# Between the feed-forwards: another order of the items, the last tile turned in the score bank, prefix tiles turned by two engines in turn

### Which function is being tuned?

```python
x = x + 0.5 * _L0_ffn_ref(_layernorm(x), w_gate, w_up, w_down)      # FP4 rounding of x, h and weights
x = x + _L0_attn_ref(_layernorm(x), ...)
x = x + 0.5 * _L0_ffn_ref(_layernorm(x), w_gate, w_up, w_down)

def _L0_attn_ref(x, ...):
    x = x + _mamba2(_layernorm(x, ln1_w, ln1_b), ...)
    x = x + _mlp(_layernorm(x, ln2_w, ln2_b), ...)                  # 256 -> 1024, gelu, 1024 -> 256
    return x

def _mamba2(x, ...):
    zxbcdt = x @ in_proj_w.T                                        # 256 -> 512 (z) + 640 (xBC) + 8 (dt)
    dt = softplus(dt_raw + dt_bias)
    xBC = silu(causal_conv4(xBC) + conv_b)                          # xs 512, B 64, C 64
    h = exp(dt * A) * h + (dt * xs) outer B                         # for each token; y = h . C
    y = (y + D_param * xs) * silu(z)
    return rmsnorm(y, norm_w) @ out_proj_w.T
```

### Which lines change?

The plan between first_ffn 2 and the scan is written anew. Three weight pieces instead of two are rounded in each of the items k = 2 to 5, pieces 12 and 13 in k = 8 and 14 and 15 after the last split, where they were behind the first front; the low parts 8 to 11 now stand ahead of k = 8. The last own tile is turned in the score bank (both halves of it in one bank, so the affine pass and the subtraction wait for both). The ten products of pre_sums become four that accumulate over column ranges of one bank. The prefix tiles 1 and 3 are turned by ScalarE and GpSimd, and 0 and 2 by VectorE, instead of the first two and the last two. The roots of the residual tiles (once_root) go ahead of the own convolution. For the last tile of the first feed-forward ScalarE's steps h_high and h_magnitude, and the gate's silu and h_rest_high, change places. The last hunks only carry PRE_EARLY over to turned_by_act for the engines.

```diff
@@ -729,7 +729,7 @@
                 x_low()
             else:
 
-                if k == end:
+                if base == 0 and not within(k + 2):
                     h_high()
                     h_magnitude()
                 else:
@@ -750,9 +750,13 @@
             if starting and i < base or within(k + 2) and not starting:
                 h_magnitude()
             others(3)
-            h_rest_high()
+            last_of_first = base == 0 and k == end - 1
+            if not last_of_first:
+                h_rest_high()
             if within(k) and k != LAST and not (base > 0 and i == base - 1):
                 gate_silu_act(act, k, before(k - 2))
+            if last_of_first:
+                h_rest_high()
             if starting and i == base:
                 h_magnitude()
             if within(k + 3):
@@ -1059,7 +1063,10 @@
 
         def m_turned(b):
 
-            return ip[0:2] if b == 0 else (yx, seg[0])
+            return ip[0:2] if b == 0 else (yx, seg[0]) if b == 1 else (sc[:, 0:GT], sc[:, 0:GT])
+
+        def turned_columns(b, kt):
+            return columns(b) if b < 2 else slice(kt * P, (kt + 1) * P)
 
         def columns(b):
             return slice(BATCHES[b][1] * P, BATCHES[b][2] * P)
@@ -1070,10 +1077,10 @@
             pe.wait_ge(m_xn_ready, b + 1)
 
             if b > 1:
-                pe.wait_ge(m_xlo_ready, b * KD)
+                pe.wait_ge(dt_used, PREFIX + 1)
             for kt in range(KD):
                 for t in batch(b)[1]:
-                    m = pe.transpose(m_turned(b)[kt][:, tile(t)], normed(b, t)[:, kt * P:(kt + 1) * P], ident[:, :])
+                    m = pe.transpose(m_turned(b)[kt][:, tile(t if b < 2 else kt)], normed(b, t)[:, kt * P:(kt + 1) * P], ident[:, :])
                 m.then_inc(m_xt_ready, 1)
 
         def m_affine_act(act, b):
@@ -1082,21 +1089,22 @@
                 act.activation(minus_ln1[:, :], ln1_wc[:, :], ACT.Copy, scale=-1.0).then_inc(minus_ready, 1)
                 act.wait_ge(minus_ready, 1)
             for kt in range(KD):
-                act.wait_ge(m_xt_ready, b * KD + kt + 1)
-                act.activation(m_turned(b)[kt][:, columns(b)], m_turned(b)[kt][:, columns(b)], ACT.Identity,
+                act.wait_ge(m_xt_ready, b * KD + (kt + 1 if b < 2 else KD))
+                bank = m_turned(b)[kt][:, turned_columns(b, kt)]
+                act.activation(bank, bank, ACT.Identity,
                                scale=minus_ln1[:, kt:kt + 1], bias=ln1_bc[:, kt:kt + 1]).then_inc(m_xa_ready, 1)
 
         def m_split_act(act, b):
             for kt in range(KD):
                 act.wait_ge(m_xa_ready, b * KD + kt + 1)
-                act.activation(m_xT_hi[BATCHES[b][0]][:, kt, columns(b)], m_turned(b)[kt][:, columns(b)], ACT.Copy)\
+                act.activation(m_xT_hi[BATCHES[b][0]][:, kt, columns(b)], m_turned(b)[kt][:, turned_columns(b, kt)], ACT.Copy)\
                    .then_inc(m_xhi_ready, 1)
 
         def m_split_dve(dve, b):
             g = BATCHES[b][0]
             for kt in range(KD):
-                dve.wait_ge(m_xhi_ready, b * KD + kt + 1)
-                dve.tensor_tensor(m_xT_lo[g][:, kt, columns(b)], m_turned(b)[kt][:, columns(b)],
+                dve.wait_ge(m_xhi_ready, b * KD + (kt + 1 if b < 2 else KD))
+                dve.tensor_tensor(m_xT_lo[g][:, kt, columns(b)], m_turned(b)[kt][:, turned_columns(b, kt)],
                                   m_xT_hi[g][:, kt, columns(b)].bitcast(F32), ALU.subtract).then_inc(m_xlo_ready, 1)
 
         def used_bank(g, n):
@@ -1286,11 +1294,9 @@
 
             pe.wait_ge(dt_ready, PREFIX + 1)
             pe.wait_ge(masks_ready, 5)
-            for t in range(GROUP):
-                for later in range(t, GROUP):
-                    m = pe.matmul(sc[:, t * NH:(t + 1) * NH], (after if later == t else ones)[:, :],
-                                  da[:, PREFIX, later * NH:(later + 1) * NH], start=(later == t),
-                                  stop=(later == GROUP - 1))
+            for back in range(GROUP):
+                m = pe.matmul(sc[:, 0:(GROUP - back) * NH], (ones if back else after)[:, :], da[:, PREFIX, back * NH:GROUP * NH],
+                              start=(back == 0), stop=(back == GROUP - 1), skip_group_check=True)
             m.then_inc(pre_sum_ready, 1)
 
         def pre_sums_act(act):
@@ -1303,17 +1309,16 @@
 
         def pre_turn_pe(pe, t):
             pe.wait_ge(xs_ready, PREFIX * CT + CT)
-            if t > PRE_EARLY:
-                pe.wait_ge(pre_dtx_late, t - PRE_EARLY)
-            elif t > 0:
-                pe.wait_ge(pre_x_ready, t)
+            if t > 0:
+                pe.wait_ge(pre_x_ready if turned_by_act(t - 1) else pre_dtx_late, (t - 1) // 2 + 1)
             for ct in range(DT):
                 pe.transpose(tr[:, tile(ct)], xs_prefix[:, ct, tile(t)], ident[:, :])
             pe.wait_ge(pre_exp_ready, 1)
             pe.transpose(sc[:, P:P + NS], xs_prefix[0:NS, CT - 1, tile(t)], ident[0:NS, 0:NS]).then_inc(pre_t_ready, 1)
 
 
-        PRE_EARLY = 2
+        def turned_by_act(t):
+            return t % 2 == 1
 
         def pre_turn_act(act, t):
             act.wait_ge(pre_t_ready, t + 1)
@@ -1321,14 +1326,13 @@
             act.activation(pre_dtx[t], tr, ACT.Copy).then_inc(pre_x_ready, 1)
 
         def pre_turn_pool(pool, t):
-            if t == 0:
-                pool.wait_ge(pre_scale_ready, 1)
-            pool.wait_ge(pre_x_ready, t + 1)
+            pool.wait_ge(pre_scale_ready, 1)
+            pool.wait_ge(pre_x_ready, t // 2 + 1)
             pool.tensor_tensor(heads(pre_dtx[t]), heads(pre_dtx[t]), spread(after_sum[:, t * NH:(t + 1) * NH], HD),
                                ALU.mult).then_inc(pre_dtx_ready, 1)
 
         def pre_turn_dve(dve, t):
-            if t == PRE_EARLY:
+            if t == 0:
                 dve.wait_ge(pre_scale_ready, 1)
             dve.wait_ge(pre_t_ready, t + 1)
             dve.tensor_copy(pre_bt[:, t, :], sc[:, P:P + NS]).then_inc(pre_bt_ready, 1)
@@ -1337,10 +1341,7 @@
 
         def pre_state_pe(pe, t):
             pe.wait_ge(pre_bt_ready, t + 1)
-            if t < PRE_EARLY:
-                pe.wait_ge(pre_dtx_ready, t + 1)
-            else:
-                pe.wait_ge(pre_dtx_late, t + 1 - PRE_EARLY)
+            pe.wait_ge(pre_dtx_ready if turned_by_act(t) else pre_dtx_late, t // 2 + 1)
             if t == 0:
 
                 pe.wait_ge(dt_used, OWN + 1)
@@ -1658,32 +1659,35 @@
         for k in range(2, 6):
             PLAN += [("first_ffn", k, {1: [("rest_weights", 5)] if k == 2 else [], 2: [("stats", k - 3)] if k > 2 else [],
                                        3: [("low", k - 3)] if k > 2 else [],
-                                       5: [("high", 2 * k - 4), ("high", 2 * k - 3)] + ([("centre", k - 3)] if k > 2 else [])
+                                       5: [("high", 3 * k - 6 + n) for n in range(3)] + ([("centre", k - 3)] if k > 2 else [])
                                        + ([("low", 4)] if k == 5 else [])})]
-        PLAN += [("first_ffn", 6, {2: [("stats", 3)], 3: [("low", 3), ("root", 0)],
-                                   5: [("centre", 3), ("scale", 0), ("high", 8), ("low", 5)]}),
-                 ("first_ffn", 7, {2: [("stats", 4)], 5: [("low", 6), ("low", 7), ("centre", 4), ("m_turn", 0), ("m_affine", 0)]}),
-                 ("first_ffn", 8, {3: [("m_hi", 0), ("stats", 5), ("m_lo", 0)], 5: [("centre", 5)]}),
+        PLAN += [("first_ffn", 6, {2: [("stats", 3), ("root", 0)], 3: [("low", 3)], 5: [("centre", 3), ("scale", 0), ("low", 5)]}),
+                 ("first_ffn", 7, {2: [("stats", 4)], 4: [("centre", 4)],
+                                   5: [("low", 6), ("low", 7), ("m_turn", 0), ("m_affine", 0)]})]
+        PLAN += [("low", n) for n in range(8, 12)]
+        PLAN += [("first_ffn", 8, {3: [("m_hi", 0), ("stats", 5), ("m_lo", 0)], 5: [("centre", 5), ("high", 12), ("high", 13)]}),
                  ("channel", PREFIX, 0),
                  ("first_ffn", 9, {1: [("centre", 6)], 2: [("stats", 6), ("channel", PREFIX, 1)], 3: [("root", 1), ("dt", PREFIX)],
                                    4: [("scale", 1)], 5: [("dt_turn", PREFIX)]}),
-                 ("high", 9), ("high", 10), ("high", 11), ("low", 8), ("low", 9), ("low", 10), ("low", 11),
-                 ("conv", PREFIX, 0), ("m_turn", 1), ("channel", PREFIX, 2), ("dt_start", PREFIX), ("m_affine", 1),
-                 ("exponent_root",), ("dt_exp", PREFIX), ("conv", PREFIX, 1), ("dt_recip", PREFIX), ("first_ffn", 10, {2: [("stats", 7)]}),
-                 ("channel", PREFIX, 3), ("m_hi", 1), ("channel", PREFIX, 4), ("root", 2), ("m_lo", 1), ("centre", 7), ("scale", 2),
-                 ("conv", PREFIX, 2), ("m_turn", 2), ("m_affine", 2), ("m_hi", 2), ("dt_log", PREFIX), ("dt_rest", PREFIX),
-                 ("m_lo", 2), ("conv", PREFIX, 3), ("z_product", 0), ("dt", OWN), ("z_product", 1), ("channel", OWN, 0),
```

(34 more changed lines are left out.)

### What does the profiler show before the change?

How to read it: one execution, slowest core, us unless ns; L and a number is a source line. 1 busy time by engine, 2 the same in 40 slices (tenths; PEclk the granted TensorE clock), 3 DMA queues, 4 the chain that set the end, 5 groups by cost and what they waited for, 6 DMA issues and landing times.

```text
span 290.6 us, 3653 instructions; the slowest of 8 cores (287.4 to 290.6 us)
## 1 busy us (share of the span) xinstructions
PE 223.3 (77%) x1182; PEld 174.1 (60%) x1182; DVE 200.3 (69%) x423; ACT 146.9 (51%) x312; POOL 145.9 (50%) x205
## 2 busy tenths in 40 slices
PE   0049768699999697957949886799977996968785
PEld 0026555587887496744837452567557996756774
DVE  4889999869897675619560863557995457696581
ACT  2245656267775446873286345303455455544442
POOL 2575677556767444337455057945442043524540
PEclk9999799699999869995996999559999999999999
DMA  6997100000000000000000000000000000000001
GB/s 190 268 317 194 22 0 2 2 0 0 2 0 1 2 0 0 3 0 0 0 0 0 20 0 0 1 3 0 0 0 2 1 2 0 1 0 2 0 18 54
DMA packets 8050, 8.07 MB, mean 28 GB/s; under 512 B 2592, under 2 KB 7200, under 8 KB 8032
## 3 DMA queue, kind: packets, MB, share of 16 engines
q1 hardware_dynamic: 7216, 7.06, 8.7%
q10 hardware_dynamic: 816, 0.79, 0.9%
HBM read 7.19 MB, written 0.52 MB: 27 GB/s over the span
## 4 chain that ended last, share of the span: by engine, by line
PE 35%; DVE 26%; ACT 17%; POOL 12%; issue 7%; DMA 1%; ACTq 1%; SPq 0%; DVEq 0%; POOLq 0%
PE gu L300 5%; PE gu L301 5%; PE gu L302 5%; POOL hq L545 3%; POOL hq L548 2%; DVE h_room L644 2%; DVE h_room L577 2%; DVE w L403 2%; DMA w<-in_L_ffn_w_gate 1%; ACT h_magic L326 1%; PE hT_ps L312 1%; PE hT_ps L307 1%; DVE gu L317 1%; PE gu L1347 1%; ACT d_h L1628 1%
## 5 line engine op out<-in xcount | busy, mean ns | idle before, releaser
L300 PE MATMUL gu<-gu_hi,f_xT_hi 128*128 128x512 f32 (+1 forms) x72 | 30.8, 427 | 4.4 <-DVE h_room L644 2.6
L545 POOL TENSOR_TENSOR hq<-h_magic,h_room 128x704 f32<-128x704 bf16 (+1 forms) x12 | 18.5, 1544 | 26.4 <-DVE h_room L644 26.4
L301 PE MATMUL gu<-gu_lo,f_xT_hi 128*128 128x512 f32 (+1 forms) x72 | 29.2, 405 | 0.0
L302 PE MATMUL gu<-gu_hi,f_xT_lo 128*128 128x512 f32 (+1 forms) x72 | 29.0, 403 | 0.0
L531 POOL TENSOR_TENSOR xq<-x_magic,f_xn 128x256 f32<-128x256 bf16 x12 | 8.3, 692 | 24.9 <-DVE f_xn L636 24.9
L300 PE MATMUL xd<-dn_hi,hT_hi 128*128 128x256 f32 x60 | 18.8, 313 | 1.4 <-ACT hT_lo L719 0.7
L300 PEld LDWEIGHTS gu<-gu_hi,f_xT_hi 128*128 128x128 f32 x72 | 15.0, 208 | 7.4 <-DVE h_room L644 3.3
L307 PE MATMUL gu<-ident,wq 128*128 128x128 f32 x24 | 5.2, 356 | 16.3 <-POOL wq L418 14.9
L301 PE MATMUL xd<-dn_lo,hT_hi 128*128 128x256 f32 x60 | 17.2, 286 | 0.0
L302 PE MATMUL xd<-dn_hi,hT_lo 128*128 128x256 f32 x60 | 17.1, 285 | 0.0
L577 DVE TENSOR_TENSOR h_room<-h_room,gu 128x704 f32<-128x704 f32 x12 | 10.5, 877 | 8.9 <-ACT h_room L661 8.9
(11 more groups left out here) (319 smaller groups left out, 792.2 us busy)
## 6 DMA issues: line engine op xcount, KB each, us to landing
in_raw<-in_L_attn_in_proj_w SPq DMA_DIRECT2D x1, 1160.0 KB, 12.4
fc_raw<-in_L_attn_fc_w SPq DMA_DIRECT2D x1, 1024.0 KB, 19.1
pj_raw<-in_L_attn_proj_w SPq DMA_DIRECT2D x1, 1024.0 KB, 19.9
X<-in_L_attn_x ACTq DMA_DIRECT2D x3, 256.0 KB, 13.8
w<-in_L_ffn_w_down SPq DMA_DIRECT2D x2, 352.0 KB, 8.4
out_raw<-in_L_attn_out_proj_w SPq DMA_DIRECT2D x1, 512.0 KB, 17.0
out_x<-X SPq DMA_DIRECT2D x4, 128.0 KB, 1.7
w<-in_L_ffn_w_gate SPq DMA_DIRECT2D x1, 384.0 KB, 3.4
```

The lines of the kernel that those rows point to most:

```text
L300: pe.matmul(out, w_hi, m_hi, start=start, stop=False, skip_group_check=shared)
L301: pe.matmul(out, w_hi, m_lo, start=False, stop=False, skip_group_check=shared)
L302: return pe.matmul(out, w_lo, m_hi, start=False, stop=stop, skip_group_check=shared)
L545: pool.tensor_tensor(hq[:, odd, cols], h_magic[:, odd, cols], h[:, odd, cols], ALU.subtract)\
```

### How long did it take before?

| what | value |
|---|---|
| time, median of 3 runs | 291.88 us (291.82 to 292.41) |
| time of the profiled execution | 292.37 us |
| its span, slowest core | 290.6 us (cores: 287.4 to 290.6) |
| busy: TensorE, VectorE, ScalarE, GpSimd | 223.3, 200.3, 146.9, 145.9 us |
| 60 to 84 us (first feed-forward) | TensorE busy 22.87 of 24.00, ScalarE 17.39 |
| 124 to 133 us | TensorE busy 4.18 of 9.00, ScalarE 7.29 |
| 133 to 144 us | TensorE busy 11.00 of 11.00, granted clock 0.79 |
| 172 to 200 us (scan) | TensorE busy 23.25 of 28.00, granted clock 0.76 |
| 200 to 291 us | granted clock 1.00 |

### Faster or slower?

The kernel now needs 6.7% less time.

The changed kernel takes 272.70 us, median of 4 runs (271.87 to 273.07), beside 292.14 for the kernel before: the ratio is 0.9326 (95% interval 0.9294 to 0.9358), 19.4 us off where 8.0 were forecast.

What follows compares the result with a forecast made beforehand. The prediction held that no engine is full between the two feed-forwards: TensorE idles for ScalarE, and the chain waits for ScalarE's postponed work. Sum: 291.9 - 4.7 - 1.3 - 3.0 + 1.0 = 283.9 us, range 278.5 to 288.5.

Steps and rivals of the forecast that it cites:

- The start of the scan: First gated output's square waits behind ScalarE's residual scaling and weight roundings; roots and roundings move earlier: 4.7 us off.
- The decay sums: Between the feed-forwards, ten little products (2.15 us) become four wider ones (0.86 us): 1.3 us off the chain.
- TensorE's waits for the last own tile's normalisation: Before the scan, the 4.8 us wait falls as three weight roundings, an affine pass and a split leave the last scaling's front.
- the prefix silus: TensorE's 4.1 us wait for them is filled by products that stood ahead; with the normalisation wait, 3 of 8.9 us counted.
- other dependences bind soon behind: Reason given for counting only 3 of the 8.9 us of TensorE's waits for normalisation and prefix silus.
- A third weight rounding in each of four early tiles: ScalarE rounds a third piece in four first-stage tiles, about 0.54 us each, half hidden: 1.0 us back.
- The clock: Granted clock of 0.76 in 172 to 200 us may rise when idle stretches go; nothing certain counted.
- The discount: For TensorE's two waits before the scan, only 3 of the 8.9 us were counted as gain.

### Why the forecast had the direction and less than half of the size

The main cause: between the feed-forwards the items stand in another order in the programs of four engines, and waits that one engine's order put on another's chain are gone. With the new forms (four wide decay products, the last own tile turned in the score bank, prefix tiles turned by two engines in turn, ScalarE's exchanges) but the whole old order the kernel took 291.5 and 291.9 us, with both 272.7, beside 292.1 to 293.1 for the kernel before: about 18 of the 19.4 us are the order's. TensorE's clock has a part in it that was not separated: ahead of the scan TensorE's idle time fell by 8.0 us and its busy time by 7.0, with the granted clock up from 0.87 to 0.96.

The clearest of the waits: before, the last residual sum of the first feed-forward started on VectorE at 129.65 us, right behind a reciprocal that had waited 6.04 us for ScalarE, and in the changed order at 119.46. The Trainium skill, in PSUM — Partial Sum Buffer, section "Engine vs sequencer instructions", says that the queues of ScalarE, VectorE and GpSimd are strict FIFO. By that rule an item that waits holds all behind it, and the trace agrees.

Below, the gated output is the product with the gate that ends a scan tile, and tile 5 is the fifth tile of the first feed-forward, added to the residual at about 97 us.

- The start of the scan. The forecast was that the square of the first gated output would no longer stand behind the residual's roots and scaling and four weight roundings, for 4.7 us. Right in mechanism, too high in size: with those put back alone the square was 4.7 us late again, but the next gated output came only 3.5 us later, and the kernel lost 3.1 us. On the slowest core the fourth came 5.0 us later, 1.5 of it between the second and the third, at a granted clock of 0.90 instead of 1.00; the stage behind then ran 2.4 us shorter at 1.00 instead of 0.97.
- The decay sums, ten small products made four wide ones, forecast 1.3 us. They went from 2.30 to 0.94 us. All three forms (these products, the last tile's turn, the prefix turns) put back in the new order cost 1.4 us; the new forms alone, in the old order, gave 1.4. What the products alone are worth was not tried.
- TensorE's waits for the last own tile's normalisation (4.8 us) and for the prefix silus (4.1 us), forecast 3 of these 8.9 us because "other dependences bind soon behind". This is the step that failed, in size and in its reasons. The first wait was put down to three weight roundings, an affine pass and a split that stood ahead of the last scaling. The three roundings, put back alone, cost 1.0 us, hardly clear of noise. The items between the next-to-last item of the first feed-forward and the last tile's split, put back in their old order without these roundings, cost 3.8 us. There the last residual is held on VectorE behind the reciprocal of dt, which waits for an exponential that ScalarE reaches late: behind a wait of 3.13 us for a product, a channel pass and the affine pass of 1.20 us. So the affine pass has a part, but ahead of the residual; the split has none to be seen, as the turn follows the residual in 2.9 us with it and in 3.9 without. The items from the own tiles' products to the scan's first front, the prefix silus among them, cost 3.3 us in their old order. "Other dependences bind soon behind" was asserted with no row: the last own tile's turn came 9.2 us earlier (123.39 instead of 132.55), nearly twice the wait of 4.8 that was there to be had. Some 3 of these are the prefix roots (next point); the rest is mostly the residual, which no longer stands behind the reciprocal. From tile 5 to the first gated output some 14 us went (77.6 to 63.4, medians over the cores).
- Not in the sum at all: the roots of the prefix tiles. One slot earlier on GpSimd, they take away a wait of ScalarE of 3.3 us in the item of the feed-forward in which tile 5 ends. Put back alone they cost 3.3 us at the end of the kernel. The wait was in the list of ScalarE's waits, and the move is in the diff as one word that goes from slot 3 to slot 2.
- A third weight rounding in each of four early tiles, forecast 1.0 us back: nothing to see. Tile 5 is added at 94.7 to 97.5 us over the eight cores, before at 95.7 to 97.0.
- The clock, counted as nothing certain: on the slowest cores it rose from 0.87 to 0.96 ahead of the scan and from 0.83 to 0.90 in it, and fell from 1.00 to 0.97 behind it, where 2 us were lost.

So the sum named places where one engine waited and priced them one by one, with a discount. The discount was the error: the order was changed on all engines at once, and what it left out or cut down (the roots, the half of the order with the last residual, the half with the silus) cost 3.3 + 3.8 + 3.3 = 10.4 us when put back one by one, against the 3.0 counted for it. Another 4 us or so of the order's 18 show in no return of a single part, and where they lie stays open.

### What carries over to other kernels?

When a diff reorders a list that all engines follow, read each engine's waits in the stretch and ask for each whether the thing waited for, and what stands behind the waiter, is moved; an item that moves by one place past a long one may be worth all of the wait. A discount for "the next dependence" needs the row of that dependence and a look at whether the change moves it too. In this kernel work with no hurry (weights for a later stage) cost nothing to be seen in the first feed-forward, 1.0 us where the chain's input had only just come, and made the chain 4.7 us late at the start of the scan, where the input was waiting. Returns of single parts need not add up to the whole: here five of them cost 14.5 us and the whole order about 18.

### What did the runs show of the hardware?

The stage behind the scan, the same instructions in all these kernels, took 71.3 to 71.4 us from the start of the fourth gated output to the end of the last residual on cores at a granted clock of 1.00, 72.5 to 73.0 at 0.98, 73.8 to 73.9 at 0.97, 73.5 to 74.1 at 0.95 and 75.6 to 75.8 at 0.93. The slowest core was often one of those with a low clock there. In the changed kernel the clock falls to its lower level for a time in the second feed-forward, where TensorE is busy 8.69 of 12 us; the mean granted clock is 0.86 (columns: the stretch, its length, busy time of TensorE, its weight loads, VectorE, ScalarE, GpSimd with counts, the granted clock, DMA):
```profile
236.00:248.00 12.00, 8.69 (x32) 6.47 (x32) 7.82 (x16) 3.89 (x7) 4.21 (x4) 0.86 0.00 0
```
In the kernel with the old order and the new forms the mean of the whole stage is lower still on the slowest core:
```profile
212.00:288.00 76.00, 61.96 (x388) 54.99 (x388) 44.85 (x108) 34.29 (x76) 23.53 (x30) 0.93 0.02 6
```
On that core the fourth gated output comes at 211.9 us, on the slowest core before at 217.1, and only 0.8 us of it is left at the end (spans 289.8 and 290.6 us): a gain at one mark is not yet one at the end. What sets off the fall on some cores and not on others, no run shows.

A change of ScalarE's function table takes 1.28 us in the timeline of the changed kernel, here with no gap on either side:
```profile
135.87 0.20 ACT L1304 ACTIVATE after_sum<-gu 128x32 f32<-128x32 f32 x1
...
136.08 1.28 ACT L1290 ACT_TABLE_LOAD   x1
...
137.38 2.71 ACT L1290 ACTIVATE xs_prefix<-xs_prefix 128x512 f32<-128x512 f32 x5
```
The Trainium skill, in ScalarE: Activation LUTs, section "What ACT_TABLE_LOAD costs", gives 1283 ns for the load and about 1380 ns more for a drain. The load agrees; of the drain this place shows nothing (136.08 + 1.28 = 137.36, and the silu starts at 137.38), and the measurement decides.
